# The first feed-forward stage: softmax normalisation ahead of the transposes, and a new order of TensorE's products

## The chip, the core and the metric

The kernel runs on one core of one Trainium2 chip. The core has a matrix engine (TensorE, PE in the rows; its weight loads are PEld), a vector engine (VectorE, DVE), a scalar engine (ScalarE, ACT), GpSimd (POOL) and a queue engine for transfers (SyncE, SP). Each works through its own list of instructions in order; they wait for one another by semaphores. The metric is the device time of one execution in microseconds, the median of several runs.

## The reference, cut to what matters

The program is four layers of cross attention and feed-forward on an input of 2 batches, 1024 tokens and 256 features. The change lies in the first "feed-forward" (`_L0_ffn_ref`), itself a transformer of two layers with local attention in 8 heads of 64 over windows of 128 tokens:

```
for l in range(2):
    h = shift_token(x)                              # half of the features one token later
    q, k, v = split(h @ wqkv[l])                    # 256 -> 3 x 512
    q, k = l2norm(q) * qs, l2norm(k) * ks; q, k = rotary_xpos(q, k)
    sim = 8 * q @ k^T                               # own window and the one before: 256 keys
    attn = softmax(where(mask, -max, sim))          # exp(...) / sum
    x = x + (attn @ v) @ wo
    h = layernorm(shift_token(x)) * lg + lb
    a, g = split(h @ w1 + b1)
    x = x + (a * gelu(g)) @ w2 + b2
```

## The kernel before

`l0_ffn` (L876) works on tiles of 128 tokens; with 16 tiles and two layers there are 32 tiles to pass. Every engine runs one `step(old, now, new, after)` per tile, and in it holds four tiles in different stages: `new` gets its projections q, k, v (`qkv`, L1065), squares, norms, rotation and transposes of q and k (`qk_transposed`, L1075); `now` gets attention from `scores` (L1083) to the layer norm's transposed input (`h2_transposed`); `old` gets the feed-forward, `ffn_up` in three pairs of 128-wide pieces, gelu and product (`gates` on ScalarE, `gated` on VectorE), and `ffn_down`; `after` gets its input transposed. Nothing but the code's order inside each `step` and the semaphores sets the schedule: there is no planner. In 30 of the steps `old`, `now` and `new` are all present.

Attention of one tile: `scores` writes four PSUM banks, two heads each. VectorE (`maxima`, L1387) adds the mask and takes the row minimum, pair by pair; ScalarE (`probs`, L1250) takes the exponential of each head and its row sum `den`. TensorE transposes the 16 blocks of exponentials (`probs_transposed`, L1097); VectorE copies two banks of them to SBUF (`copy_pT`, L1409), ScalarE the other two (L1259). `mixed` (L1105) multiplies them by v. The division by the row sums comes after that product: VectorE takes the reciprocals of all 8 heads (`reciprocals`, L1413), GpSimd spreads them to 512 columns (`widened`, L1015), TensorE transposes these in four blocks (L1109), ScalarE copies them (`copy_rdenT`, L1264), and VectorE multiplies them into the mixed heads on the way out of PSUM (`mix`, L1418). Then `attention_out` (L1121), `add_attention`, `shifted` (L1128: two products with a shift matrix), `shifted_stats` (L1436), whose second half waits for `shifted`.

Three places where an engine's order ties others together:

- `ffn_up(old, 2)` and `ffn_down(old, 0)` wait for `ff_ready`, which `gated` raises after `gates` of the pair. `ffn_up`'s third pair uses the bank of the first.
- ScalarE loads the table for gelu (`load_table(ACT.Gelu)`, L1309) after its last copy of the attention part, and the table for exp after the gates; each load is followed by a one-element activation.
- On VectorE `gated(old, 1)` (L1508) stands behind `shifted_stats(now)` (L1506), and in the second layer the statistics of a finished tile (`stats_of`, L1468) stand ahead of `copy_kT(new)` (L1518), which `scores` of the next step waits for.

## Time and profile before

| what | value |
|---|---|
| time, three runs | median 1713.56 us (1713.27 to 1715.69) |
| the profiled execution | 1716.55 us, span 1714.6 us |
| mean granted TensorE clock over the span | 0.907 |
| PE busy, 183 to 877 us (full steps of this stage) | 686.36 of 694.00 us, granted clock 1.00 |
| DVE, ACT, POOL busy in the same stretch | 498.47, 410.28, 185.36 us |

The profile has one line per group of instructions: start or count, engine, line of the kernel, operation, what it writes and reads, shape and type. Matmuls in fp32 are recorded as two each, so a group of 8 products in the code shows as 16 records. Ends of matmuls are modelled; the distance from one group's start to the next group's start is the firmer reading. A bracket `[idle before <-releaser]` at the end of a row gives how long the engine stood idle before it and which instruction released it.

### The profile page before, as it was taken

What the parts mean: (1) busy time and instruction counts of PE and PEld (TensorE: products, weight loads), DVE (VectorE), ACT (ScalarE), POOL (GpSimd) and SP (SyncE); (2) the same over time, 40 slices, a digit from 0 to 9 for tenths busy, and PEclk for the clock granted to TensorE, in tenths of its full rate; (3) what the DMA queues carried; (4) which work ended last, traced back from release to release, by engine and by line L of the source; (5) the groups of instructions that cost most, each with busy time, mean ns of one, the idle gap of its engine ahead of it and who ended that gap; (6) DMA issues with size and microseconds to landing.
All of it is one profiled execution on the core that took longest, in us unless ns stands there. A gap on an engine that the chain in (4) does not pass through costs nothing. (4 is left out here: it accounts for less than half of the span.)

```text
span 1714.6 us, 30492 instructions
## 1 busy us (share of the span) xinstructions
PE 1425.7 (83%) x9374; PEld 1143.5 (67%) x9375; DVE 1040.3 (61%) x2850; ACT 744.1 (43%) x1776; POOL 438.5 (26%) x474
## 2 busy tenths in 40 slices
PE   1987999999999999999997888199565699549992
PEld 1774677777777777777875557188442488438992
DVE  3425776767767777777765663667687576532223
ACT  0312555556555656655553342045286244112330
POOL 3312222222222223322321146111212100056321
PEclk9978999999999999999998899599785799669996
DMA  8000000000001000000005353430100000122104
GB/s 307 3 1 1 1 2 1 0 1 0 0 26 33 1 2 0 0 0 0 1 1 201 128 174 102 169 130 0 38 1 1 4 0 0 50 62 75 46 29 153
DMA packets 29224, 74.73 MB, mean 44 GB/s; under 512 B 7778, under 2 KB 13171, under 8 KB 27346
## 3 DMA queue, kind: packets, MB, share of 16 engines
q1 hardware_dynamic: 22322, 55.58, 8.8%
q0 software_dynamic: 6816, 18.14, 3.4%
q8 instruction: 38, 0.62, 0.1%
q14 instruction: 48, 0.39, 0.1%
HBM read 54.36 MB, written 20.88 MB: 44 GB/s over the span
## 5 line engine op out<-in xcount | busy, mean ns | idle before, releaser
L1069 PE MATMUL banks<-l_ffn_in_wqkv,l_ffn_hT 128*128 128x512 f32 x384 | 181.9, 611 | 0.8 <-ACT l_ffn_hT L1232 0.8
L1152 PE MATMUL banks<-l_ffn_h2T,l_ffn_in_w 128*128 128x128 f32 x1408 | 175.7, 277 | 0.0
L1152 PEld LDWEIGHTS banks<-l_ffn_h2T,l_ffn_in_w 128*128 128x128 f32 x1408 | 167.0, 192 | 7.4 <-issue 5.8
L1254 ACT ACTIVATE l_ffn_work<-l_ffn_work,l_ffn_att_bias 128x256 f32<-128x256 f32 x256 | 126.4, 495 | 76.6 <-DVE l_ffn_att_bias L1405 76.6
L1283 ACT ACTIVATE l_ffn_gate<-banks,l_ffn_layer_cols 128x128 f32<-128x128 f32 x160 | 51.7, 364 | 185.2 <-PE banks L1152 170.3
L1069 PEld LDWEIGHTS banks<-l_ffn_in_wqkv,l_ffn_hT 128*128 128x128 f32 x384 | 69.2, 193 | 75.6 <-issue 74.4
L1160 PE MATMUL banks<-l_ffn_in_w,l_ffn_ff 128*128 128x256 f32 (+1 forms) x384 | 107.8, 396 | 1.3 <-DVE l_ffn_ff L1458 0.5
L1018 POOL TENSOR_TENSOR l_ffn_rden_wide<-l_ffn_att_rden,ones 128x512 f32<-128x512 f32 x32 | 33.2, 1039 | 261.8 <-DVE l_ffn_att_rden L1416 261.8
L2396 DVE COPY l_plan_c_all<-l_ffn_in_w 128x1024 f32 x39 | 31.0, 794 | 102.3 <-PE banks L2330 90.2
L265 POOL TENSOR_TENSOR rstd<-mean_var,neg_half 128x1 f32 x48 | 26.3, 549 | 257.0 <-DVE mean_var L258 257.0
L1291 ACT ACT_TABLE_LOAD x68 | 87.2, 1283 | 1.2
L1092 PE MATMUL banks<-l_ffn_in_kT,l_ffn_qT 64*128 64x256 f32 x512 | 78.1, 397 | 1.7 <-DVE l_ffn_in_kT L1384 1.7
L2330 PEld LDWEIGHTS banks<-l_experts_rowT,l_plan_c_all 128*128 128x128 f32 x624 | 78.0, 197 | 2.0
L2330 PE MATMUL banks<-l_experts_rowT,l_plan_c_all 128*128 128x128 f32 x624 | 77.9, 280 | 0.0
L1160 PEld LDWEIGHTS banks<-l_ffn_in_w,l_ffn_ff 128*128 128x128 f32 (+1 forms) x384 | 62.8, 189 | 21.4 <-issue 10.6
L1101 PEld LDWEIGHTS banks<-ident,l_ffn_work 128*128 128x128 f32 x512 | 57.9, 142 | 27.3 <-issue 14.8
L2339 PE MATMUL banks<-l_ffn_in_w,l_experts_upT 128*128 x312 | 75.5, 386 | 0.4 <-issue 0.4
L1458 DVE SCALAR_TENSOR_TENSOR l_ffn_ff<-banks,l_ffn_layer_cols,l_ffn_gate 128x128 f32<-128x128 f32 x192 | 58.3, 344 | 26.2 <-ACT l_ffn_gate L1283 21.3
L1023 POOL TENSOR_TENSOR l_ffn_rstd<-l_ffn_ve,neg_half 128x1 f32<-128x1 f32 x32 | 20.1, 628 | 208.9 <-DVE l_ffn_ve L1442 208.9
L1008 POOL TENSOR_TENSOR l_ffn_rn<-l_ffn_ss,neg_half 128x8 f32<-128x8 f32 x32 | 52.6, 1643 | 78.9 <-DVE l_ffn_ss L1357 78.9
L1101 PE MATMUL banks<-ident,l_ffn_work 128*128 128x128 f32 x512 | 65.3, 277 | 6.3 <-ACT l_ffn_work L1254 6.3
L1092 PEld LDWEIGHTS banks<-l_ffn_in_kT,l_ffn_qT 64*128 64x128 f32 x512 | 60.7, 190 | 6.6 <-issue 1.2
(429 smaller groups left out, 3444.0 us busy)
## 6 DMA issues: line engine op xcount, KB each, us to landing
l_plan_rows<-l_plan_pairs SPq DMA_DIRECT2D x16, 512.0 KB, 7.9
l_ffn_in_w<-in_L_w SPq DMA_DIRECT2D x2, 4096.0 KB, 17.5
l_ffn_in_down<-in_L_down SPq DMA_DIRECT2D x1, 4096.0 KB, 14.0
l_plan_pairs<-l_plan_rows SPq DMA_DIRECT2D x4, 1024.0 KB, 7.0
l_plan_table<-l_plan_rows SPq DMA_DIRECT2D x8, 512.0 KB, 2.8
l_ffn_in_wqkv<-in_L_wqkv SPq DMA_DIRECT2D x1, 3072.0 KB, 12.6
l_ffn_in_w<-in_L_w SPq DMA_DIRECT2D x4, 640.0 KB, 12.3
x_res<-in_x SPq DMA_DIRECT2D x4, 512.0 KB, 5.3
```

Source lines behind the costliest of these rows:

```text
L1008: p.tensor_tensor(rn[:, m.b, HEADS:], ss[:, m.b, HEADS:], e.neg_half[:, 0:HEADS], ALU.pow).then_inc(s.norm_ready.sem, 1)
L1069: mm = pe.matmul(ps[:, (Q, K, V)[n], :], hT[:, m.b, m.odd, ch, 1 - ch:P + 1 - ch], wqkv[:, bass.ds(m.layer, 1), ch, n * INNER:(n + 1) * IN ...
L1092: mm = pe.matmul(ps[:, SCORES + 2 * g + n, half * 2 * P:(half + 1) * 2 * P], qT[own, m.b, j, :], flat(kT[own, m.b, j, :, :]), start=True, ...
L1101: mm = pe.transpose(ps[:, SCORES + j, n * P:(n + 1) * P], work[:, m.b, 2 * j + n // 2, (n % 2) * P:(n % 2 + 1) * P], e.ident[:])
L1152: mm = pe.matmul(ps[:, HIDDEN[pair], to:to + P], w1[:, ch, at:at + P], h2T[:, ch, m.b, :], start=(j % 2, n, ch) == (0, 0, 0), stop=ch == D ...
L1160: mm = pe.matmul(ps[:, DOWN, 0:D], ff[units(j), j, :], w2[units(j), bass.ds(m.layer, 1), j, :].rearrange("p l n -> p (l n)"), start=j == 0 ...
L1254: ex = nc.scalar.activation(work[:, m.b, slot, :], work[:, m.b, slot, :], ACT.Exp, bias=bias[:, m.b, slot:slot + 1], scale=-1.0, accum_out ...
L1283: g = nc.scalar.activation(gate[:, j, :], ps[:, HIDDEN[pair], of:of + P], ACT.Gelu, bias=cols[:, col:col + 1])
L1291: act.link(nc.scalar.activation(unused[:], zero, func))
L1458: ins = v.scalar_tensor_tensor(ff[own, j, :], ps[own, HIDDEN[pair], of:of + P], cols[own, col:col + 1], gate[own, j, :], ALU.add, ALU.mult)
L2330: mm = pe.matmul(ps[m.j][:, f * P:(f + 1) * P], up_w[:, m.j, at:at + P], rowT[:, m.j, ch, :], start=(f, ch) == (0, 0), stop=ch == DCH - 1, ...
L2339: mm = pe.matmul(ps[3 + m.j][:, 0:D], upT[:, m.j, f, :], down_weight(x, f), start=f == 0, stop=f == MCH - 1)
```

## The change

The exponentials themselves are multiplied by the reciprocals, before they are transposed. VectorE takes the reciprocals in four pairs of heads, each one pair behind the minima; GpSimd multiplies the four pairs (512 columns each, in place); TensorE's transposes of the exponentials wait for these products instead of the exponentials. The spread reciprocals, their four transposes, their copy and VectorE's multiplication go; the mixed heads are copied out of PSUM by ScalarE instead (`copy_oT`).

The order changes as well. On TensorE v is projected right after q and k, `ffn_up(old, 0)` stands between the transposed exponentials and the product with v, `attention_out` and `shifted` each stand one `ffn_up` pair later, and `qk_transposed` stands ahead of `ffn_down(old, 0)`. On VectorE `rotate_cos` and `norms` of the new tile stand ahead of the copies of the transposed exponentials. On ScalarE `copy_v` stands ahead of its copies of the transposed exponentials.

```diff
                 def step(old, now, new, after):          # GpSimd
                     if now:
-                        widened(now)
+                        scale_probs(now)
...
+                def scale_probs(m):
+                    for j in range(4):
+                        own = slice(2 * j, 2 * j + 2)
+                        p.wait_ge(s.rden_ready.sem, s.rden_ready.at(m.turn, 4 * (m.k - 1) + j + 1))
+                        p.tensor_tensor(work[:, m.b, own, :], work[:, m.b, own, :], rden[:, m.b, own].unsqueeze(2).broadcast_to((P, 2, 2 * P)),
+                                        ALU.mult).then_inc(s.scaled.sem, 1)
...
                 def probs_transposed(m):                 # TensorE
                     for j in range(4):
-                        pe.wait_ge(s.probs_ready.sem, s.probs_ready.at(m.turn, 4 * (m.k - 1) + j + 1))
+                        pe.wait_ge(s.scaled.sem, s.scaled.at(m.turn, 4 * (m.k - 1) + j + 1))
...
                 def mixed(m):
                     pe.wait_ge(s.pT_dve.sem, s.pT_dve.at(m.turn, 2 * m.k))
-                    pe.wait_ge(s.rden_wide.sem, s.rden_wide.at(m.turn, m.k))
-                    for j in range(4):
-                        mm = pe.transpose(ps[:, RDEN_T, j * P:(j + 1) * P], rden_wide[:, j * P:(j + 1) * P], e.ident[:])
-                    mm.then_inc(s.mixT_psum.sem, 1)
...
                         qkv(new, 1)
+                        qkv(new, 2)
                     if now:
                         probs_transposed(now)
-                    if new:
-                        qkv(new, 2)
-                    if now:
-                        mixed(now)
                     if old:
...
                         ffn_up(old, 0)
                     if now:
-                        attention_out(now)
+                        mixed(now)
                     if old:
                         ffn_up(old, 1)
                     if now:
-                        shifted(now)
+                        attention_out(now)
                     if old:
                         ffn_up(old, 2)
+                    if now:
+                        shifted(now)
+                    if new:
+                        qk_transposed(new)
+                    if old:
                         ffn_down(old, 0)
                     if after:
                         y_transposed(after)
-                    if new:
-                        qk_transposed(new)
...
-                def copy_rdenT(m):                       # ScalarE
+                def copy_oT(m):
+                    a.wait_ge(s.mixed_psum.sem, s.mixed_psum.at(m.turn, m.k))
+                    a.wait_ge(s.out_psum.sem, s.out_psum.at(m.turn, m.k - 1))
+                    nc.scalar.copy(flat(oT[:]), ps[:, MIXED, :]).then_inc(s.mix_ready.sem, 1)
...
                         low.then_inc(s.bias_ready.sem, 1)  # VectorE, maxima
+                        if j > 0:
+                            reciprocals(m, j - 1)
+                    reciprocals(m, 3)
...
                         maxima(now)
-                        copy_pT(now, 0)
-                        reciprocals(now)
-                        copy_pT(now, 1)
...
                         rotate_cos(new)
                         norms(new)
+                    if now:
+                        copy_pT(now, 0)
+                        copy_pT(now, 1)
+                    if new:
                         rotate_sin(new)
-                    if now:
-                        mix(now)
-                    if new:
                         rotate_sum(new)
```

TensorE, from the last four transposes of exponentials (L1101 before, L1100 after) to the product with `wo` (L1124, L1119), inside the loop over steps; `l_ffn_in_vv` is v, `l_ffn_h2T` the feed-forward's input. Before:

```order
L1101 MATMUL banks<-ident,l_ffn_work 128x128 x4
L1069 MATMUL banks<-l_ffn_in_wqkv,l_ffn_hT 128x512 x2
L1106 REGISTER_ALU
L1109 MATMUL banks<-ident,l_ffn_rden_wide 128x128 x4
L1117 MATMUL banks<-l_ffn_pT,l_ffn_in_vv 64x128 x16
L1152 MATMUL banks<-l_ffn_h2T,l_ffn_in_w 128x128 x8
L1122 REGISTER_ALU
L1124 MATMUL banks<-l_ffn_in_wo,l_ffn_oT 128x256 x4
```

The same place after:

```order
L1100 MATMUL banks<-ident,l_ffn_work 128x128 x4
L1147 MATMUL banks<-l_ffn_h2T,l_ffn_in_w 128x128 x8
L1105 REGISTER_ALU
L1112 MATMUL banks<-l_ffn_pT,l_ffn_in_vv 64x128 x16
L1147 MATMUL banks<-l_ffn_h2T,l_ffn_in_w 128x128 x8
L1117 REGISTER_ALU
L1119 MATMUL banks<-l_ffn_in_wo,l_ffn_oT 128x256 x4
```

The v projection has left this place (it stands ahead of the transposes), the four transposes of the reciprocals are gone, and between transposes and the product with v stands one pair of `ffn_up` alone.

TensorE, from the two shift products (L1130 and L1131 before, L1125 and L1126 after) to the next tile's input transposes (L1062, L1061); L1079 and L1078 are the transposes of q and k, L1160 and L1155 `ffn_down`. Before:

```order
L1130 MATMUL banks<-l_ffn_y,l_ffn_in_shift 128x128
L1131 MATMUL banks<-l_ffn_y,l_ffn_in_shift 128x128
L1147 ISA
L1152 MATMUL banks<-l_ffn_h2T,l_ffn_in_w 128x128 x6
L1158 REGISTER_ALU
L1160 MATMUL banks<-l_ffn_in_w,l_ffn_ff 128x256 x2
L1060 REGISTER_ALU
L1062 MATMUL banks<-ident,l_ffn_ys 128x128 x2
L1079 MATMUL banks<-ident,l_ffn_work 128x128 x8
```

After:

```order
L1147 MATMUL banks<-l_ffn_h2T,l_ffn_in_w 128x128 x6
L1125 MATMUL banks<-l_ffn_y,l_ffn_in_shift 128x128
L1126 MATMUL banks<-l_ffn_y,l_ffn_in_shift 128x128
L1078 MATMUL banks<-ident,l_ffn_work 128x128 x8
L1153 REGISTER_ALU
L1155 MATMUL banks<-l_ffn_in_w,l_ffn_ff 128x256 x2
L1058 ISA
L1059 REGISTER_ALU
L1061 MATMUL banks<-ident,l_ffn_ys 128x128 x2
```

Between the shift products and the first pair of `ffn_down` stood the six products of `ffn_up`'s third pair; now the eight transposes of q and k stand there.

ScalarE, from the exponentials (L1254 before, L1249 after) to the gates (L1283, L1278), in one step. Before:

```order
L1254 ACTIVATE l_ffn_work,l_ffn_att_den<-l_ffn_work,l_ffn_att_bias 128x256 x8
L1237 ACTIVATE l_ffn_pT<-banks 128x1024
L1262 COPY l_ffn_pT<-banks 128x512 x2
L1243 COPY l_ffn_in_vv<-banks 128x512
L1267 COPY l_ffn_rdenT<-banks 128x512
L1291 ACT_TABLE_LOAD
L1291 ACTIVATE l_ffn_unused<-zero_eps 128x1
L1283 ACTIVATE l_ffn_gate<-banks,l_ffn_layer_cols 128x128 x5
```

After:

```order
L1249 ACTIVATE l_ffn_work,l_ffn_att_den<-l_ffn_work,l_ffn_att_bias 128x256 x8
L1232 ACTIVATE l_ffn_pT<-banks 128x1024
L1238 COPY l_ffn_in_vv<-banks 128x512
L1257 COPY l_ffn_pT<-banks 128x512 x2
L1262 COPY l_ffn_oT<-banks 128x512
L1286 ACT_TABLE_LOAD
L1286 ACTIVATE l_ffn_unused<-zero_eps 128x1
L1278 ACTIVATE l_ffn_gate<-banks,l_ffn_layer_cols 128x128 x5
```

The copy ahead of the table load was that of the transposed reciprocals; it is now that of the mixed heads, which TensorE writes later.

## Rows read from the trace of the kernel before

**Rows 1.** Timeline of TensorE, one step: start, duration, engine, line, operation, records.

```profile
416.28 0.48 PE L1092 MATMUL banks<-l_ffn_in_kT,l_ffn_qT 64*128 64x256 f32 x1
...
425.63 0.60 PE L1109 MATMUL banks<-ident,l_ffn_rden_wide 128*128 128x128 f32 x4
426.16 1.97 PE L1117 MATMUL banks<-l_ffn_pT,l_ffn_in_vv 128*64 128x128 f32 x32
428.05 2.05 PE L1152 MATMUL banks<-l_ffn_h2T,l_ffn_in_w 128*128 128x128 f32 x16
429.94 1.89 PE L1124 MATMUL banks<-l_ffn_in_wo,l_ffn_oT 128*128 128x256 f32 x8
...
433.46 0.39 PE L1130 MATMUL banks<-l_ffn_y,l_ffn_in_shift 128*128 128x128 f32 x2
...
435.44 1.13 PE L1160 MATMUL banks<-l_ffn_in_w,l_ffn_ff 128*128 128x256 f32 x4
...
436.63 1.04 PE L1079 MATMUL banks<-ident,l_ffn_work 128*128 128x128 f32 x8
437.50 1.03 PE L1160 MATMUL banks<-l_ffn_in_w,l_ffn_ff 128*128 128x256 f32 x4
...
439.12 0.48 PE L1092 MATMUL banks<-l_ffn_in_kT,l_ffn_qT 64*128 64x256 f32 x1
```

**Rows 2.** Timeline of VectorE, the same step.

```profile
419.63 0.16 DVE L1390 TENSOR_SCALAR l_ffn_att_scale<-l_ffn_rn 128x2 f32<-128x2 f32 x1
...
423.41 0.19 DVE L1416 RECIPROCAL l_ffn_att_rden<-l_ffn_att_den 128x8 f32<-128x8 f32 x1
423.52 0.64 DVE L1411 COPY l_ffn_pT<-banks 128x512 f32<-128x512 f32 x1
424.07 1.23 DVE L1363 TENSOR_TENSOR l_ffn_work<-banks,l_ffn_in_rot 128x1024 f32<-128x1024 f32 x1
425.21 1.21 DVE L1356 TENSOR_REDUCE l_ffn_ss<-l_ffn_pT 128x16 f32<-128x1024 f32 x1
...
426.57 0.69 DVE L1368 TENSOR_TENSOR l_ffn_work<-banks,l_ffn_in_rot 128x512 f32<-128x512 f32 x1
...
434.10 0.30 DVE L1440 BATCH_NORM_STATS2 l_ffn_bn<-banks 128x6 f32<-128x128 f32 x1 [1.43 <-PE banks L1131]
...
434.78 0.61 DVE L1458 SCALAR_TENSOR_TENSOR l_ffn_ff<-banks,l_ffn_layer_cols,l_ffn_gate 128x128 f32<-128x128 f32 x2
```

**Rows 3.** Timeline of ScalarE, the same step.

```profile
419.78 0.19 ACT L1254 ACTIVATION_READ_ACCUMULATOR l_ffn_work<-l_ffn_work,l_ffn_att_bias 128x1 f32 x1
...
422.82 1.00 ACT L1237 ACTIVATE l_ffn_pT<-banks 128x1024 f32<-128x1024 f32 x1
...
426.34 0.59 ACT L1267 COPY l_ffn_rdenT<-banks 128x512 f32<-128x512 f32 x1
...
430.14 0.62 ACT L1283 ACTIVATE l_ffn_gate<-banks,l_ffn_layer_cols 128x128 f32<-128x128 f32 x2 [1.71 <-PE banks L1152]
...
436.20 1.28 ACT L1291 ACT_TABLE_LOAD   x1
...
437.88 0.37 ACT L1231 COPY l_ffn_hT<-banks 128x256 f32<-128x256 f32 x1 [0.18 <-ACT l_ffn_unused L1291]
```

**Rows 4.** Groups of GpSimd by line and form: count, busy us, mean ns.

```profile
L824 POOL TENSOR_TENSOR l_ffn_in_rot<-l_ffn_in_rot,l_ffn_in_qk_scale 128x512 f32<-128x512 f32 x4 | 4.9, 1265 | 39.4 <-ACTq L791 39.4
```

**Rows 5.** Timeline of all engines in a later stage, around 1241 us.

```profile
1240.54 0.43 DVE L3030 TENSOR_SCALAR l_ffn_scratch<-l_ffn_scratch 128x512 f32<-128x512 f32 x1 [1.25 <-ACT l_ffn_scratch L2997]
1241.05 1.04 POOL L3062 TENSOR_TENSOR l_ffn_quantised<-l_ffn_scratch,l_ffn_kept_magic 128x512 bf16<-128x512 f32 x1 [13.30 <-DVE l_ffn_scratch L3030]
1241.24 1.12 DVE L3030 TENSOR_SCALAR l_ffn_scratch<-l_ffn_scratch 128x512 f32<-128x512 f32 x1 [0.28 <-ACT l_ffn_scratch L2997]
```

**Rows 6.** Timeline of all engines, one step of the second layer.

```profile
710.45 0.39 PE L1130 MATMUL banks<-l_ffn_y,l_ffn_in_shift 128*128 128x128 f32 x2
...
714.77 0.69 DVE L1384 COPY l_ffn_in_kT<-banks 128x512 f32<-128x512 f32 x1
```

More of the change, by code:

```diff
@@ L1013, in q_norms @@
                      .then_inc(s.q_norm_ready.sem, 1)
-                def widened(m):
-                    p.wait_ge(s.rden_ready.sem, s.rden_ready.at(m.turn, m.k))
-                    p.wait_ge(s.mixT_psum.sem, s.mixT_psum.at(m.turn, m.k - 1))
-                    p.tensor_tensor(rden_wide[:].rearrange("p (h x) -> p h x", x=DH), rden[:, m.b, :].unsqueeze(2).broadcast_to((P, HEADS, DH)),
-                                    e.ones[:, 0:1].unsqueeze(2).broadcast_to((P, HEADS, DH)), ALU.mult).then_inc(s.rden_wide.sem, 1)
+                def scale_probs(m):
[4 more added lines that the diff above has]
+                                        ALU.mult).then_inc(s.scaled.sem, 1)
                 def shift_rstd(m):
@@ L1262, in copy_pT @@
                         nc.scalar.copy(flat(pT[:, m.b, 4 * j:4 * j + 4, :]), ps[:, SCORES + j, :]).then_inc(s.pT_act.sem, 1)
-                def copy_rdenT(m):
-                    a.wait_ge(s.mixT_psum.sem, s.mixT_psum.at(m.turn, m.k))
-                    a.wait_ge(s.mix_ready.sem, s.mix_ready.at(m.turn, m.k - 1))
-                    nc.scalar.copy(flat(rdenT[:]), ps[:, RDEN_T, :]).then_inc(s.mixT_ready.sem, 1)
+                def copy_oT(m):
+                    a.wait_ge(s.mixed_psum.sem, s.mixed_psum.at(m.turn, m.k))
+                    a.wait_ge(s.out_psum.sem, s.out_psum.at(m.turn, m.k - 1))
+                    nc.scalar.copy(flat(oT[:]), ps[:, MIXED, :]).then_inc(s.mix_ready.sem, 1)
                 def affine_h2T(m):
@@ L1302, in step @@
                         squares(new)
-                    if now:
-                        copy_pT(now)
                     if new:
@@ L1307, in step @@
                     if now:
-                        copy_rdenT(now)
+                        copy_pT(now)
+                        copy_oT(now)
                     load_table(ACT.Gelu)
@@ L1411, in copy_pT, with reciprocals @@
                     v.tensor_copy(flat(pT[:, m.b, 4 * j:4 * j + 4, :]), ps[:, SCORES + j, :]).then_inc(s.pT_dve.sem, 1)
[L1413 to L1422 removed]
+                def reciprocals(m, j):
+                    v.wait_ge(s.probs_ready.sem, s.probs_ready.at(m.turn, 4 * (m.k - 1) + j + 1))
+                    v.wait_ge(s.scaled.sem, s.scaled.at(m.turn, 4 * (m.k - 3) + j + 1))
+                    v.reciprocal(rden[:, m.b, 2 * j:2 * j + 2], den[:, m.b, 2 * j:2 * j + 2]).then_inc(s.rden_ready.sem, 1)
                 def add_attention(m):
@@ L1494, in step @@
                         norms(new)
+                    if now:
+                        copy_pT(now, 0)
+                        copy_pT(now, 1)
+                    if new:
                         rotate_sin(new)
-                    if now:
-                        mix(now)
-                    if new:
                         rotate_sum(new)
@@ L1524, in _ @@
                 layers(v, dve, lambda layer: None, first, step)
-        end(turns, *four, s.scores_psum, s.probs_ready, s.probsT_psum, s.bias_ready, s.pT_act, s.pT_dve, s.hid_psum, s.gate_ready, s.ff_ready)
+        end(turns, *four, s.scores_psum, s.probs_ready, s.rden_ready, s.scaled, s.probsT_psum, s.bias_ready, s.pT_act, s.pT_dve, s.hid_psum, s.gate_ready, s.ff_ready)
         end(HALF, s.ln_var, s.ln_rstd)
```

19 lines of the change are left out of this document (4 added, 15 removed).

## The prediction

> **What bounds the kernel now.** I read the busy shares by stretch first, then the timelines of TensorE, VectorE and ScalarE over one step, then GpSimd's groups. The stage of the change is a chain of equal steps. In one of them [rows 1] TensorE begins the scores at 416.28 and those of the next step at 439.12: a step is 22.84 us. None of TensorE's rows there carries a bracket of idle time: it sets the pace. The rows of VectorE and ScalarE [rows 2, 3] do carry brackets, and nearly all of these name TensorE as the releaser. So a saving counts in full where it is TensorE's, and nothing where it is another engine's; a cost counts where TensorE is made to wait. I write t for the time since a step's scores began (416.28 is t = 0), and walk through a step of the new order with the distances of the old one.
>
> **What TensorE is spared.** The four transposes of the widened reciprocals take 425.63 to 426.16: 0.53 us a step [rows 1]. What else went with them (the widening on GpSimd, a copy on ScalarE, a multiplication on VectorE) stood on engines with idle time. TensorE's other products are the same ones in another order.
>
> **First place: GpSimd's products, and the copies ahead of the product with v.** From scores to the end of the transposes of the exponentials TensorE has 9.35 us of work (416.28 to 425.63), the same in both orders, since v only changes places with the transposes; one pair of ffn_up follows (428.05 to 429.94, 1.89). TensorE would begin the product with v at t = 11.24.
>
> Do the transposes wait for GpSimd? Eight transposes take 0.87 (436.63 to 437.50 [rows 1]), so 16 take 1.75, and the first four want their product at t = 7.60, the last four at 8.91. The first reciprocal takes VectorE's place at 419.63 [rows 2] but needs ScalarE's row sum, ready at 419.97 (419.78 + 0.19 [rows 3]), t = 3.69. With 0.05 for a release (VectorE ended at 435.39, TensorE followed at 435.44 [rows 1, 2]) and 0.19 for the reciprocal it is done at 3.93, and GpSimd starts at about 4.0 (it followed VectorE by 0.08 at 1241.05 [rows 5]). A GpSimd product of 512 columns is not in this stage; the nearest rows are 1.04 us (one operand broadcast, as here [rows 5]) and 1.27 (both operands read in full [rows 4]). I take 1.04. Four back to back end at 8.2; the last two are held by their reciprocals a little, for the last exponentials end at about t = 6.9. The last product ends near 8.3, before 8.91. At 1.27 it would end at 9.1, 0.2 late, which the next wait swallows. So GpSimd costs nothing up to about 1.3 us a product.
>
> VectorE's minima of the third pair begin later by the reciprocal (0.11, from 423.41 to 423.52 [rows 2]) and by its wait for ScalarE: 419.63 becomes 420.02 + 0.11, 0.50 late at most, 0.11 at least. Part of it disappears in ScalarE's queue of exponentials; I take 0.30. The squares ended at 423.82, t = 7.54 [rows 3]; now 7.84. VectorE then goes on with rotate_cos (1.14, 424.07 to 425.21) and norms (1.36, 425.21 to 426.57), and only behind these come the two copies of transposed exponentials (0.55 and 0.64) [rows 2]: 7.89 + 1.14 + 1.36 + 0.55 + 0.64 = 11.58, and TensorE is released at 11.63. It was free at 11.24: **a wait of 0.39**. In the old order the copies stood ahead of rotate_cos. The bounds of 0.11 and 0.50 make it 0.20 to 0.59.
>
> **Second place: the gelu table.** The product with v takes 1.89 (426.16 to 428.05) and ends at 13.52. ScalarE sees it 0.20 later (429.94 to 430.14, [rows 1, 3]) and copies the mixed heads (0.59, as the copy at 426.34): 14.31. Only now may it load the gelu table. The load, its one-element activation and the wait behind it took 436.20 to 437.88, 1.68 [rows 3]: 15.99. Two gates take 0.62, VectorE's products 0.61 (434.78 [rows 2]), with two releases of 0.05: ffn_up's third pair may start at 17.32. TensorE has the second pair and the output product until then, 3.52 (429.94 to 433.46): free at 17.04, **a wait of 0.28**. Before, the load lay hidden under ffn_up's first pair: the gates at 430.14 waited for TensorE, not for the table.
>
> The Trainium skill prices a change of table higher (ScalarE: Activation LUTs, section What ACT_TABLE_LOAD costs): 1.28 us of load plus 1.38 of drain, 2.66 together. The trace shows 1.68 from the load to the next copy, so the row stands; by the page, an estimate, this wait would be 0.98 longer and the total some 29 us higher; with the row against it I give it no chance of its own.
>
> **Third place: the shift products.** They now stand behind ffn_up's third pair, and VectorE's order is unchanged: the second pair of gated stands behind the statistics that wait for the shift. That chain runs from 433.46 (shift) over 434.10 (statistics) and 434.78 (gated) to 435.44 (ffn_down): 1.98, and ended on VectorE's release [rows 1, 2]. Before, the third pair lay under it, 1.54 with its wait; its 12 records at the rate of 16 in 1.89 are 1.42, so it ran 0.12 longer than it had to. Now only the shift itself (4 records at the transposes' rate, 0.44) and the q and k transposes (0.87) lie under it: TensorE stands **0.67** before ffn_down. The third pair ends at 17.32 + 1.42 = 18.74, ffn_down begins at 20.72. The first of ffn_down and the input transposes follow (435.44 to 436.63, 1.19), then the rest (437.50 to 439.12, 1.62): the next scores at 23.53.
>
> **Sum.** Per step -0.53 - 0.12 + 0.39 + 0.28 + 0.67 = +0.69. Thirty steps have all three tiles present: +20.7. In the second layer the copy of the keys ends late: 714.77 + 0.69 against a shift at 710.45 [rows 6], with a release 5.06 behind it, whereas TensorE would be at the scores 4.79 behind it (1.98 + 1.19 + 1.62): 0.27 more in the 10 full steps that carry those statistics, +2.7. Two steps at the end and the start only save the transposes, -1.1. Together +22.3 us. The profiled execution took 1716.55 us, so 1738.9 on its terms; it stood 3.0 above the median, and on the median of 1713.56 the forecast is 1735.9.
>
> **Rivals.**
>
> *The copies, the table and the statistics are covered after all.* If VectorE's and ScalarE's chains are shorter than my rows make them, TensorE stays the bound. For it speaks that a wait of 0.3 or 0.4 is small against chains of four or five instructions; against it that each link is a measured distance, and that the third place is a whole chain read in one piece. It decides where the copies are done by t = 11.24, the first gates' products by 17.04 and the second's as the q and k transposes end. Then a step loses 0.65: 30 x 0.65 + 1.1 = 20.6 less, 1693.
>
> *Only the third wait is real.* Without the first two a step changes by -0.53 - 0.12 + 0.67 = +0.02, and with the second layer's 2.7 and the -1.1 the time is 1715.8, no change to be told.
>
> *VectorE is held by GpSimd.* In a later stage one and the same VectorE instruction took 0.43 us alone and 1.12 us when it began 0.19 into a GpSimd product; it ended 0.27 after that product [rows 5]. Here the reciprocals and a one-element copy fall inside GpSimd's products. The second reciprocal, at about t = 4.74, would end 0.27 after the first product (4.0 + 1.04 + 0.27 = 5.33) instead of at 4.93: the fourth pair of minima, the exponentials, the squares and the copies all come 0.40 later, and the first wait grows by 0.40: 30 x 0.40 = 12 more, 1747.9. Against it: these are two columns, not 512, and most VectorE work in that span reads PSUM. It decides where reciprocals last over 0.4 us. The Trainium skill states the mechanism (SBUF — State Buffer, section Who interferes with whom): VectorE and GpSimd share a pair of SBUF ports that one instruction holds to its end, and the other stands still; among VectorE's work this concerns copies and scalar operations from SBUF to SBUF and those with two SBUF inputs. The trace agrees with it in those two rows of 0.43 and 1.12.
>
> **How the numbers follow.** Forecast 60%, held by GpSimd 14%, only the third wait 12%, TensorE still the bound 12%, 2% for what I don't see. The forecast's own range: the first wait from 0.20 to 0.59, the second 0.1 either way, so -0.29 to +0.30 a step, 1727 to 1745. With the rivals on either side it goes from 1715 to 1750 and leaves out the fast case and little more. 0.2% is 3.4 us, about what a measurement can tell. Faster: the covered case, 12%. Within it: the third wait alone, 12%. Slower: the rest, 76%.
>
> **What would show it.** In the profile of the changed kernel the step should be 23.5 us, TensorE should show idle time before the product with v (released by VectorE's copy, about 0.4), before ffn_up's third pair (released by gated, about 0.3) and before ffn_down's first pair (about 0.7), and none before the transposes of the exponentials. GpSimd's four products should take near 1.04 each, the reciprocals below 0.2. Wrong would be: reciprocals of 0.5 or more, products above 1.3, a gelu load that no longer lies between the copy and the gates, or a step of 22.3 without brackets.

## The result and the profile after

The changed kernel takes 1753.38 us (median of 8 runs, 1752.31 to 1758.49), the kernel before 1713.41 beside it (8 runs, 1711.99 to 1715.69). The ratio is 1.0237, 95% interval 1.0224 to 1.0249. It is slower, as forecast, but by 40 us and not by 22; the time lies 3.4 above the upper end of the range (1750). The profiled execution took 1757.19, its span is 1755.4.

The same step as in [rows 1], in the trace of the changed kernel; TensorE's timeline (columns as there):

```profile
426.75 0.48 PE L1091 MATMUL banks<-l_ffn_in_kT,l_ffn_qT 64*128 64x256 f32 x1
...
434.35 1.91 PE L1100 MATMUL banks<-ident,l_ffn_work 128*128 128x128 f32 x16
436.10 1.95 PE L1147 MATMUL banks<-l_ffn_h2T,l_ffn_in_w 128*128 128x128 f32 x16
438.66 1.97 PE L1112 MATMUL banks<-l_ffn_pT,l_ffn_in_vv 128*64 128x128 f32 x32 [0.61 <-DVE l_ffn_pT L1408]
440.55 2.05 PE L1147 MATMUL banks<-l_ffn_h2T,l_ffn_in_w 128*128 128x128 f32 x16
...
444.33 1.60 PE L1147 MATMUL banks<-l_ffn_h2T,l_ffn_in_w 128*128 128x128 f32 x12
445.77 0.39 PE L1125 MATMUL banks<-l_ffn_y,l_ffn_in_shift 128*128 128x128 f32 x2
...
447.76 1.13 PE L1155 MATMUL banks<-l_ffn_in_w,l_ffn_ff 128*128 128x256 f32 x4 [0.51 <-DVE l_ffn_ff L1449]
...
450.57 0.48 PE L1091 MATMUL banks<-l_ffn_in_kT,l_ffn_qT 64*128 64x256 f32 x1
```

This step takes 23.82 (426.75 to 450.57) against 22.84 in [rows 1]. Of the three waits that were forecast, two carry a bracket: the product with v waits for VectorE's copies, ffn_down for `gated`. The second one is too small for a bracket and shows in the distance alone. The transposes of the exponentials (L1100) have no bracket: in this step GpSimd is in time. (At the turns of the loops it is not; see below.)

VectorE's timeline ahead of the product with v, where [rows 2] had the copies first:

```profile
434.85 1.23 DVE L1357 TENSOR_TENSOR l_ffn_work<-banks,l_ffn_in_rot 128x1024 f32<-128x1024 f32 x1 [0.87 <-ACT l_ffn_pT L1232]
435.99 1.21 DVE L1350 TENSOR_REDUCE l_ffn_ss<-l_ffn_pT 128x16 f32<-128x1024 f32 x1
...
437.32 1.28 DVE L1408 COPY l_ffn_pT<-banks 128x512 f32<-128x512 f32 x2
```

ScalarE's, the rows that answer to [rows 3]:

```profile
433.60 1.01 ACT L1232 ACTIVATE l_ffn_pT<-banks 128x1024 f32<-128x1024 f32 x1
...
440.74 0.58 ACT L1262 COPY l_ffn_oT<-banks 128x512 f32<-128x512 f32 x1 [3.81 <-PE banks L1112]
441.35 1.28 ACT L1286 ACT_TABLE_LOAD   x1
442.64 0.20 ACT L1286 ACTIVATE l_ffn_unused<-zero_eps 128x1 f32<-128x1 f32 x1
443.01 1.14 ACT L1278 ACTIVATE l_ffn_gate<-banks,l_ffn_layer_cols 128x128 f32<-128x128 f32 x4 [0.17 <-ACT l_ffn_unused L1286]
```

The squares end at 434.61, t = 7.86, where 7.84 was forecast. VectorE's next instruction starts 0.24 later, not 0.05, and its two copies take 1.28, not 1.19; TensorE starts 0.67 after it was free at t = 11.24. The 0.24 is not the same in every step. In the two steps beside this one the squares end at 411.01 and 458.47, and VectorE starts 0.03 and 0.12 later:

```profile
410.01 1.00 ACT L1232 ACTIVATE l_ffn_pT<-banks 128x1024 f32<-128x1024 f32 x1
411.04 1.23 DVE L1357 TENSOR_TENSOR l_ffn_work<-banks,l_ffn_in_rot 128x1024 f32<-128x1024 f32 x1 [0.65 <-ACT l_ffn_pT L1232]
...
457.47 1.00 ACT L1232 ACTIVATE l_ffn_pT<-banks 128x1024 f32<-128x1024 f32 x1
458.59 1.22 DVE L1357 TENSOR_TENSOR l_ffn_work<-banks,l_ffn_in_rot 128x1024 f32<-128x1024 f32 x1 [0.39 <-ACT l_ffn_pT L1232]
```

The trace has register instructions in VectorE's queue between the end of the squares and this multiplication: two in the step with 0.24 (at 434.64 and 434.75), one in the step with 0.12, none in the step with 0.03. The three steps take 23.81, 23.74 and 23.65.

The gelu load stands between the copy and the gates and takes 1.66 with its wait (441.35 to 443.01).

The whole stage can be laid out by the starts of the shift product: 32 of them, so 31 steps. From the first to the last it is 755.23 us after and 716.38 before, 38.85 more. The nine ordinary steps of the first layer's loop are 23.74 on average against 22.84; the four steps at the turns of the two loops took 25.23, 25.16, 23.94 and 23.92 before, and take 26.77, 26.73, 28.54 and 28.06 now; the one at the crossing of the layers went from 24.60 to 28.67. So there are two things to explain: why an ordinary step (one of those nine) loses 0.90 and not 0.69, and where the other 11 us come from, which the forecast did not have at all.

### The profile page after: what moved, and what is told of

Its sections match the earlier page's. It is cut to its first block and busy times, and to the rows that moved or that the text cites. A ratio compares the mean times of both kernels' runs of the same rounds, so it can differ in the third digit from the quotient of the medians.

```text
span 1755.4 us, 30491 instructions
## 1 busy us (share of the span) xinstructions
PE 1427.5 (81%) x9246; PEld 1132.7 (65%) x9247; DVE 1036.0 (59%) x2914; ACT 749.0 (43%) x1776; POOL 536.8 (31%) x570
## 5 line engine op out<-in xcount | busy, mean ns | idle before, releaser
L1147 PE MATMUL banks<-l_ffn_h2T,l_ffn_in_w 128*128 128x128 f32 x1408 | 182.7, 283 | 0.7
L1068 PE MATMUL banks<-l_ffn_in_wqkv,l_ffn_hT 128*128 128x512 f32 x384 | 176.6, 610 | 0.8 <-ACT l_ffn_hT L1227 0.8
L1017 POOL TENSOR_TENSOR l_ffn_work<-l_ffn_work,l_ffn_att_rden 128x512 f32<-128x512 f32 x128 | 131.1, 1043 | 142.7 <-DVE l_ffn_att_rden L1413 142.6
L1249 ACT ACTIVATE l_ffn_work<-l_ffn_work,l_ffn_att_bias 128x256 f32<-128x256 f32 x256 | 126.9, 497 | 88.9 <-DVE l_ffn_att_bias L1399 88.0
L1155 PE MATMUL banks<-l_ffn_in_w,l_ffn_ff 128*128 128x256 f32 (+1 forms) x384 | 107.6, 396 | 16.2 <-DVE l_ffn_ff L1449 16.2
L1155 PEld LDWEIGHTS banks<-l_ffn_in_w,l_ffn_ff 128*128 128x128 f32 (+1 forms) x384 | 62.9, 189 | 37.8 <-DVE l_ffn_ff L1449 23.7
L1112 PE MATMUL banks<-l_ffn_pT,l_ffn_in_vv 128*64 128x128 f32 x1024 | 64.7, 280 | 20.0 <-DVE l_ffn_pT L1408 20.0
L1100 PEld LDWEIGHTS banks<-ident,l_ffn_work 128*128 128x128 f32 x512 | 59.3, 145 | 33.5 <-POOL l_ffn_work L1017 19.5
L1100 PE MATMUL banks<-ident,l_ffn_work 128*128 128x128 f32 x512 | 67.8, 283 | 11.5 <-POOL l_ffn_work L1017 11.3
L1278 ACT ACTIVATE l_ffn_gate<-banks,l_ffn_layer_cols 128x128 f32<-128x128 f32 x160 | 48.5, 367 | 65.7 <-PE banks L1147 60.6
L1091 PE MATMUL banks<-l_ffn_in_kT,l_ffn_qT 64*128 64x256 f32 x512 | 74.2, 395 | 2.2 <-ACT l_ffn_qT L1243 1.3
```

Of the source, the lines that this page charges most:

```text
L1017: p.tensor_tensor(work[:, m.b, own, :], work[:, m.b, own, :], rden[:, m.b, own].unsqueeze(2).broadcast_to((P, 2, 2 * P)), ALU.mult).then_i ...
L1068: mm = pe.matmul(ps[:, (Q, K, V)[n], :], hT[:, m.b, m.odd, ch, 1 - ch:P + 1 - ch], wqkv[:, bass.ds(m.layer, 1), ch, n * INNER:(n + 1) * IN ...
L1091: mm = pe.matmul(ps[:, SCORES + 2 * g + n, half * 2 * P:(half + 1) * 2 * P], qT[own, m.b, j, :], flat(kT[own, m.b, j, :, :]), start=True, ...
L1100: mm = pe.transpose(ps[:, SCORES + j, n * P:(n + 1) * P], work[:, m.b, 2 * j + n // 2, (n % 2) * P:(n % 2 + 1) * P], e.ident[:])
L1112: mm = pe.matmul(ps[n * DH:(n + 1) * DH, MIXED, j * P:(j + 1) * P], vv[:, m.b, c, h * DH:(h + 1) * DH], pT[:, m.b, 2 * slot_of(h) + c, :], ...
L1147: mm = pe.matmul(ps[:, HIDDEN[pair], to:to + P], w1[:, ch, at:at + P], h2T[:, ch, m.b, :], start=(j % 2, n, ch) == (0, 0, 0), stop=ch == D ...
```

## Experiments on the three waits

Each group of runs has its own runs of the kernel before beside it, so ratios are the firmer numbers. Mean steps are those of the first layer's nine ordinary ones.

**Copies first.** VectorE's order as before the change:

```diff
                     if now:
                         maxima(now)
+                        copy_pT(now, 0)
+                        copy_pT(now, 1)
...
                         norms(new)
-                    if now:
-                        copy_pT(now, 0)
-                        copy_pT(now, 1)
```

> The changed kernel with one thing undone: VectorE makes its two copies of transposed exponentials ahead of the tables, rotate_cos and norms again. Theory: the wait of TensorE before the product with v (0.67 us in the changed kernel's steps) goes in every one of 30 steps, 20 us, and the wait of 2.93 us at the crossing of the layers, where the tables stood ahead of the copies, with it: about 1753 - 20 - 3 = 1730. Rival: rotate_cos and norms, now behind the copies, are late for the rotation and with it for the products of q and k or for gated, and VectorE's whole chain is what sets the step: the time stays within 5 us of 1753.

Measured: 1728.93, ratio 1.0082 (1.0055 to 1.0109). The step is 23.14 on average, 0.60 less, and 0.68 less in the one shown (23.82 to 23.14). The crossing went from 28.67 to 23.87. The rival falls: nothing that now stands behind the copies made TensorE wait as long as before.

**Last gate first.**

```diff
-                        shifted_stats(now)
...
                         gated(old, 1)
+                    if now:
+                        shifted_stats(now)
```

> The changed kernel with one thing moved: VectorE multiplies the last gate of the step ahead of the statistics of the shift, not behind them. Theory: ffn_down no longer hangs on the chain from the shift over the statistics (1.99 us in the changed kernel, 0.67 of it idle), 30 x 0.67 = 20 us: about 1733. Rival: the statistics come as much later, and what hangs on them (the rstd of GpSimd, ScalarE's normalized rows, the inputs of the next ffn_up) makes TensorE wait in another place: within 5 us of 1753.

Measured: 1736.09, ratio 1.0115 (1.0094 to 1.0135). The step is 22.97, 0.77 less. The rival is half right in one place: in the second layer two of every three ordinary steps stay at about 23.6, since there the later statistics push back the copy of the keys (below).

**Table first.**

```diff
-                        copy_oT(now)
                     load_table(ACT.Gelu)
+                    if now:
+                        copy_oT(now)
```

> The changed kernel with one thing moved: ScalarE loads the gelu table ahead of its copy of the mixed heads, so that the load lies under TensorE's product with v. Theory: the second wait (forecast 0.28, measured 0.16 of TensorE before ffn_up's third pair) goes: 30 x 0.16 to 0.28 = 5 to 8 us, about 1747. Rival: what that wait lets go the third one takes, since the output product and the shift then hang on a copy that comes later or no earlier: 1753 within 2.

Measured: 1746.69, ratio 1.0186 (1.0169 to 1.0203). The step is 23.47, 0.27 less.

**All three.**

> All three moves together (copies of transposed exponentials first, gelu table ahead of the copy of the mixed heads, last gate ahead of the shift's statistics). Theory: the three waits add up and go together; a step is then what TensorE has to do, 23.73 - 0.67 - 0.16 - 0.67 = 22.2 us, and the time 1753 - 30 x 1.50 - 3 = about 1705, under the kernel before (1713). Rival: the moves uncover one another (VectorE is the bound behind all three): the sum of the single gains is not reached by more than 10 us.

Measured: 1705.75, ratio 0.9959 (0.9941 to 0.9978): 0.4% faster than the kernel before. The step is 22.10, and the three single gains add up to it: 0.60 + 0.77 + 0.27 = 1.64 = 23.74 - 22.10. TensorE in a step of this kernel:

```profile
463.01 1.97 PE L1112 MATMUL banks<-l_ffn_pT,l_ffn_in_vv 128*64 128x128 f32 x32
464.91 2.05 PE L1147 MATMUL banks<-l_ffn_h2T,l_ffn_in_w 128*128 128x128 f32 x16
...
468.52 1.50 PE L1147 MATMUL banks<-l_ffn_h2T,l_ffn_in_w 128*128 128x128 f32 x12
469.86 0.39 PE L1125 MATMUL banks<-l_ffn_y,l_ffn_in_shift 128*128 128x128 f32 x2
...
471.18 1.03 PE L1155 MATMUL banks<-l_ffn_in_w,l_ffn_ff 128*128 128x256 f32 x4
```

No bracket is left in this step. Two groups are also shorter than in the step above: the third pair of ffn_up runs 1.34 to the shift (468.52 to 469.86) where it ran 1.44 (444.33 to 445.77), and ffn_down's first group is a row of 1.03 where it was 1.13. Both follow a stop there and none here. So a stop ahead of these two groups costs 0.10 beyond its bracket: the third wait was 0.67 of idle time and gave back 0.77; the second was 0.17 (444.33 less the 444.16 at which the output product would have ended, with 3.61 for pair and output product as here) and gave back 0.27. The product with v does not show this: in the step shown it stood 0.67 and gave back 0.68.

**The old order of TensorE.** The changed kernel with the copies first, and on TensorE the products from the transposed exponentials to the shift in their old order. The projection of v and the transposes of q and k keep their new places:

```diff
                         probs_transposed(now)
+                    if now:
+                        mixed(now)
                     if old:
...
                         ffn_up(old, 0)
                     if now:
-                        mixed(now)
+                        attention_out(now)
                     if old:
                         ffn_up(old, 1)
                     if now:
-                        attention_out(now)
+                        shifted(now)
                     if old:
                         ffn_up(old, 2)
-                    if now:
-                        shifted(now)
```

> The changed kernel with VectorE's copies first (1728.9) and, on TensorE, the product with v ahead of ffn_up's first pair and the third pair behind the shift again, as in the kernel before; the first product of q, k, v still ahead of the transposes. It shows what the new order of TensorE itself is worth. Theory: the third wait (0.67) is covered by the third pair, but the product with v comes 1.89 earlier, before the last copies of transposed exponentials are done (transposes end at t = 9.35, the last copy about 0.8 later): a step near 22.2 + 0.8 = 23.0, and with the turns of the loops about 1725 to 1729. Rival: ScalarE's copy of the mixed heads, which now has less under it, is late for the output product too: over 1735.

Measured: 1730.40, ratio 1.0101 (1.0084 to 1.0117), a step of 22.99. Where the wait is now, in TensorE's timeline:

```profile
424.92 1.91 PE L1100 MATMUL banks<-ident,l_ffn_work 128*128 128x128 f32 x16
427.65 1.97 PE L1112 MATMUL banks<-l_ffn_pT,l_ffn_in_vv 128*64 128x128 f32 x32 [0.82 <-ACT l_ffn_pT L1257]
```

Only the wait behind the transposes is left, 0.82 of the forecast 0.8, and a copy of ScalarE ends it. With the copies first alone, an ordinary step of the old order (22.99) is a little shorter than one of the new (23.14); over the whole kernel the two can't be told apart (1.0101 and 1.0082, with intervals that overlap). With the gate and the table moved as well the new order comes to 22.10; the old one with these two moves was not run.

**GpSimd's price.** In the kernel with three moves (and the 75 memsets of the next section), each product in two halves:

```diff
-                        p.tensor_tensor(work[:, m.b, own, :], work[:, m.b, own, :], ...
+                        for h in (2 * j, 2 * j + 1):
+                            last = p.tensor_tensor(work[:, m.b, h:h + 1, :], work[:, m.b, h:h + 1, :], ...
```

> The kernel with three moves and 75 memsets (1694.1), each of GpSimd's four products cut into two of 256 columns: more time on GpSimd, nothing else. Two products of 512 columns end 2.04 after they begin; a 256-column sum of GpSimd takes 0.72, so two halves about 1.35 to 1.44 in place of 1.04. Theory (products cost nothing up to about 1.3): the last product, which ended 0.58 before TensorE came to it, ends 1.2 to 1.6 later and TensorE waits 0.6 to 1.0 a step: 1694 + 18 to 30 = 1712 to 1724. Rival: GpSimd has more room, because the reciprocals and not its own work set its pace: 1694 to 1698.

Measured: 1693.69, ratio 0.9878 (0.9851 to 0.9904), against 1694.05 (0.9894, 0.9873 to 0.9915) without the cut. The halves were cheaper than expected: eight back to back took 4.61 us, 0.58 each, so 1.15 a product and not 1.4, and the 1712 to 1724 of the theory did not come. The step stayed at 22.10. That a product of 1.15 costs nothing is shown; the limit of 1.3 was not reached.

## Experiments on the turns of the loops

At a turn of the second layer's loop VectorE stands idle for nothing that the profile shows. Its timeline in the changed kernel:

```profile
770.75 0.16 DVE L1467 TENSOR_TENSOR mean_var<-mv,zero_eps 128x2 f32 x1
774.06 0.28 DVE L1384 TENSOR_SCALAR l_ffn_att_scale<-l_ffn_rn 128x2 f32<-128x2 f32 x2 [3.15 <-issue]
```

and in the kernel before, at a turn of the first layer and of the second:

```profile
278.81 0.28 DVE L1390 TENSOR_SCALAR l_ffn_att_scale<-l_ffn_rn 128x2 f32<-128x2 f32 x2 [2.91 <-issue]
...
649.48 0.28 DVE L1390 TENSOR_SCALAR l_ffn_att_scale<-l_ffn_rn 128x2 f32<-128x2 f32 x2 [0.64 <-issue]
```

The long gap was there before, but only in the first layer; the change brought it to the second. In the changed kernel TensorE pays for it through GpSimd: VectorE's reciprocals come late, GpSimd's products with them, and the transposes of the exponentials, which have no bracket in an ordinary step, wait four times. TensorE at the second layer's other turn, where VectorE stood 3.38:

```profile
678.23 0.66 PE L1100 MATMUL banks<-ident,l_ffn_work 128*128 128x128 f32 x4 [1.66 <-POOL l_ffn_work L1017]
679.22 0.66 PE L1100 MATMUL banks<-ident,l_ffn_work 128*128 128x128 f32 x4 [0.34 <-POOL l_ffn_work L1017]
680.55 0.66 PE L1100 MATMUL banks<-ident,l_ffn_work 128*128 128x128 f32 x4 [0.67 <-POOL l_ffn_work L1017]
681.55 1.11 PE L1100 MATMUL banks<-ident,l_ffn_work 128*128 128x128 f32 x4 [0.34 <-POOL l_ffn_work L1017]
```

The queue that brings instructions tells the same. Transfers from 630 to 770 us, the second layer's loop, in the changed kernel (queue, packets, MB, share):

```profile
q14 instruction: 6, 0.05, 0.1%
```

In the same stretch of the kernel before that queue has no row: it brings nothing. That q14 serves VectorE is read from the times: another of its packets starts at 771.89, inside VectorE's idle time of 3.15, and VectorE goes on at 774.06. It moved 0.39 MB in 48 packets in the whole kernel before, 8 KB a packet. The Trainium skill (Runtime: NRT & Kernel Launch, section Instruction fetch mechanics) says that fetching runs ahead in sequence only, and that a taken branch to a place outside the fetched blocks waits for a DMA. The trace agrees in kind, with 2.8 to 3.4 us idle at the turns where this queue has packets; the page's block of 16 KiB is what the other instruction queue, q8, brings (0.62 MB in 38 packets), but not q14, and for it the measured 8 KB decides.

The loop is 23 instructions longer than before. To tell length from place, one-column memsets were put on VectorE into 15 us in which it waits, long before the stage. They do nothing but move what follows:

```diff
                 v.tensor_scalar(ngtop[:], ps[2][:, P:P + BATCH], -1.0, None, ALU.mult).then_inc(s.max_ready.sem, 1)
+                for n in range(62):
+                    v.memset(pad[:, n:n + 1], 0.0)
```

**The kernel before, moved by 62.**

> The kernel before with 62 one-column memsets on VectorE put into its idle 15 us around 104 to 119 us, before the feed-forward begins, and nothing else. They move all later VectorE instructions by 62 places. In the kernel before VectorE stands idle 2.9 us at both turns of the first layer's loop and only 0.6 us at both turns of the second layer's, and the instruction queue brings nothing in the second. Theory: what decides is where a loop lies against the pieces of 8 KB (0.39 MB in 48 packets) in which instructions arrive; a loop that touches one piece more does not stay in the engine's store and is fetched again at each turn. Moved by 62, the two loops should change roles: 0.6 us in the first layer, about 3 in the second, and the time within 4 us of 1713. Rival: the length of the loop or what the layer does decides; then 2.9 and 0.6 stay where they were.

One run, 1715.26. The roles changed: the four turns take 22.84, 22.84, 27.26 and 27.16 where they were 25.23, 25.16, 23.94 and 23.92. VectorE at the second layer's first turn:

```profile
644.57 0.28 DVE L1393 TENSOR_SCALAR l_ffn_att_scale<-l_ffn_rn 128x2 f32<-128x2 f32 x2 [3.12 <-issue]
```

The same instructions, in the same order, stall or don't by where they stand. Length as the sole cause falls.

**The changed kernel, moved by 86.**

> The changed kernel with 86 one-column memsets on VectorE in the same idle time. Theory of the pieces: the second layer's loop, which stood idle 3.38 and 3.15 us at its turns, drops to 0.65, and the two steps there from 28.5 and 28.1 us to about 24: 1753 - 8.5 = 1745; the first layer's loop may fit too (open from what is known), then 2 x 3 less, 1739. Rival (the loop grew, 23 instructions more per turn, and no longer fits wherever it lies): 3.2 us stay and the time stays at 1753.

Measured: 1750.93, ratio 1.0220 (1.0203 to 1.0237). The second layer's turns fell to 25.54 both, with 0.66 and 0.64 idle; the first layer's rose to 27.80 and 27.76, with 4.02 and 3.97 idle. One pair was mended; the other, which the expectation left open, got longer, so the 1745 was not reached.

**The kernel with three moves, moved by 75.**

> The kernel with all three moves (copies first, gelu table first, last gate first: 1705.8) and 75 memsets in VectorE's idle time. Theory of the pieces: the turns of the second layer's loop lose about 3.1 us each (steps of 25.89 become 22.74), those of the first, if its loop fits too, 2.4 each: 1705.8 - 6.3 - 4.8 = 1694.7, at most 1699.5 if one alone fits. Rival (length decides): 1705.8 within 2.

Measured: 1694.05, ratio 0.9894 (0.9873 to 0.9915). Both layers are mended: 22.10, 22.10, 23.38 and 23.35 at the turns, against 24.51, 24.43, 25.89 and 25.89. VectorE at the second layer's first turn:

```profile
629.92 0.28 DVE L1388 TENSOR_SCALAR l_ffn_att_scale<-l_ffn_rn 128x2 f32<-128x2 f32 x2 [0.61 <-issue]
```

**Both kernels without the long gap at any turn**, the changed one moved by 75, the one before by 30.

> The changed kernel with 75 memsets in VectorE's idle time, the number at which both loops stayed in store in the kernel with the three moves. Theory of the pieces: the turns of the first layer (steps of 26.77 and 26.73) become ordinary steps of 23.7, those of the second (28.54 and 28.06) 25.5 as with 86 memsets: 1753 - 6 - 5.6 = 1742. That is what of the slowdown came from the code's place, about 11 us; the rest, some 28 us against the kernel before, are the three waits and the crossing of the layers. Rival: the place counts for less here, since TensorE already waits at those turns for other things: over 1747.

Measured: 1743.64, ratio 1.0158 (1.0136 to 1.0181); the turns are 24.19, 24.12, 25.53 and 25.49.

> The kernel before with 30 memsets in the same idle time, so that by the theory of the pieces both of its loops stay in store. The two steps of 25.2 in the first layer become 22.84, the second layer stays at 23.93: 1713.4 - 4.7 = 1708.7. Rival: 30 places are too few or too many, one loop still straddles a piece more: 1713 within 2, with 2.9 or 3.1 us of idle time at the turns of one of the loops.

Measured: 1708.21, ratio 0.9960 (0.9944 to 0.9977); the turns are 22.84, 22.84, 23.93 and 23.92.

In all these runs queue q14 agrees: from one turn to the next of a loop with a long gap it brings five packets, of a loop without one none.

So the place of the code costs the changed kernel 110.10 - 99.33 = 10.8 us at its four turns, and cost the one before 98.25 - 93.53 = 4.7. Of the 40 us, 6 are this difference, and come from where the longer code lies, not from what it computes.

**Keys first.** In the kernel with three moves and 75 memsets, in the second layer:

```diff
+                    if new:
+                        copy_kT(new)
                     if old and old.closes and old.q > 0:
                         stats_of(old.i, old.q - 1)
-                    if new:
-                        copy_kT(new)
```

> The kernel with three moves and 75 memsets (1694.1), and in the second layer VectorE's copy of the keys ahead of the statistics of the output rows. There TensorE waits 0.36 for that copy and the steps of two of four quarters are 22.74 in place of 22.10. Theory: with the copy first they are 22.10 too: about 8 steps x 0.63 = 5 us, 1689. Rival: the addition after ffn_down, which the statistics now push back, holds the next pair: 1694 within 2.

Measured: 1692.95, ratio 0.9868 (0.9845 to 0.9891). The ordinary steps of 22.74 became 22.10 as expected, but the turns went from 23.38 and 23.35 to 23.72 and 23.68 and the steps behind the loop grew too; from the second shift to the last it is 670.35 against 672.68 (the first step, 23.59 against 21.89, was also 23.53 in the kernel with the halved products, and is left out). Of the 5 us, 2.3 arrived. That the growth elsewhere comes from the keys is not shown: the kernel with the halved products, whose keys were not moved, has 23.67 and 23.64 at these turns and 23.65 in the last step too, and against it, 674.58 from the second shift to the last, 4.2 arrived. Its ratio is the lowest of all, but its interval overlaps those of the two kernels at 1694.

## Why the prediction was right or wrong

**TensorE spared: -0.65 forecast, -0.74 measured** (22.84 to 22.10 with all three waits gone). The third pair of ffn_up takes 1.34 and not 1.42: the rate of 16 records in 1.89, from the first pair, was too slow for it.

**GpSimd free: right up to what was tried.** The group of the products, and VectorE's reciprocals, in the changed kernel (count, busy us, mean ns, idle time ahead):

```profile
L1017 POOL TENSOR_TENSOR l_ffn_work<-l_ffn_work,l_ffn_att_rden 128x512 f32<-128x512 f32 x128 | 131.1, 1043 | 142.7 <-DVE l_ffn_att_rden L1413 142.6
...
L1413 DVE RECIPROCAL l_ffn_att_rden<-l_ffn_att_den 128x2 f32<-128x2 f32 x128 | 21.2, 165 | 46.5 <-ACT l_ffn_work L1249 36.4 <-POOL l_ffn_work L1017 10.1
```

A product takes 1043 ns, the 1.04 of [rows 5]. In the step shown first the last of the four ended at t = 8.36, where 8.3 was forecast. The sign "no wait before the transposes" holds in the ordinary steps alone; at the turns of the loops GpSimd's products came late, behind VectorE. The reciprocals take 165 ns and are not held, so the rival of VectorE behind GpSimd falls here: what [rows 5] showed of a scalar operation on 512 columns did not happen to a reciprocal of two. Size and operation both differ, and no run parts them.

**First wait: 0.39 forecast, 0.60 measured, 0.67 in the step shown. This term was mis-sized.** The squares were placed within 0.02, in part by luck, since the 0.30 behind it was a value chosen between 0.11 and 0.50; the chain behind them was the right one. But from the end of the squares to VectorE's next start 0.05 was priced, and 0.24 passed in the step shown. This is not a price of ScalarE and VectorE as a pair, for the same two instructions lay 0.03 and 0.12 apart in the steps beside it; it goes with the register instructions that VectorE's queue still had to pass, and the brackets of the three steps follow it (0.61, 0.45 and 0.53). And the two copies, read one by one in [rows 2], took 0.09 more as a pair. Both measured values lie above the bounds of 0.20 to 0.59, the mean by 0.01.

**Second wait: 0.28 forecast, 0.27 measured.** The row of 1.68 for the table held (1.66). That the sum hit is partly luck: TensorE stood only 0.17, because the second pair and the output product took 3.61 and not 3.52; the 0.10 that the third pair loses behind a stop, which the forecast did not have, made up the rest. The Trainium skill's 2.66 (ScalarE: Activation LUTs, section What ACT_TABLE_LOAD costs) did not come about: by it the wait would have been about 1 us longer.

**Third wait: 0.67 forecast, 0.77 measured.** The chain from the shift to ffn_down was 1.99 where 1.98 was read. What was missing is the 0.10 that the first group loses behind a stop.

An ordinary step thus lost -0.74 + 0.60 + 0.27 + 0.77 = 0.90 in place of 0.69, or some 6 us over 30 steps.

**The keys of the second layer: +2.7 forecast, nothing measured.** The copy was late as said, and cost nothing. TensorE there, in the changed kernel:

```profile
716.21 0.39 PE L1125 MATMUL banks<-l_ffn_y,l_ffn_in_shift 128*128 128x128 f32 x2
...
721.39 2.03 PE L1091 MATMUL banks<-l_ffn_in_kT,l_ffn_qT 64*128 64x256 f32 x16
723.35 1.13 PE L1068 MATMUL banks<-l_ffn_in_wqkv,l_ffn_hT 128*128 128x512 f32 x2
```

The scores begin 5.18 behind the shift against 4.80 in the step shown first, but they then take 1.96 to the next product and not 2.35 (426.75 to 429.10, where the last group of ffn_down stands among them). I had taken the first row of the scores for the end of ffn_down. Only in the kernels with the gate moved does the copy bind: 0.36 of idle time, and steps of 22.74 or 23.6.

**The steps taken for ordinary: 0 forecast beyond the sum, about 11 us measured.** This is the step of the prediction that took the time out of its range (without these 11 us the time would lie inside it): thirty steps were counted as the one that was read. The turns of the loops cost 8.2 more than four ordinary steps' share ((110.10 - 98.25) - 4 x 0.90); 6.1 of that is the place of the code, shown by the two kernels without the long gap. The other 2 stay without it: there the product with v waits 0.88 and 0.79 at the first layer's turns and 1.06 and 1.07 at the second's, where an ordinary step has 0.45 to 0.61, and at the second's two of the transposes wait 0.33 to 0.36 each. No run takes this part by itself. In the trace of the kernel before the idle rows of 2.9 and 0.6 were there to be read, and the question what a longer loop does to them was not asked.

The crossing of the layers cost 3.2 beyond 0.90. VectorE and TensorE there, in the changed kernel:

```profile
527.92 3.42 DVE L1324 TENSOR_TENSOR l_ffn_in_rot<-l_ffn_in_rot,l_ffn_in_qk_scale 128x512 f32<-128x512 f32 x4
```

```profile
535.18 3.68 PE L1112 MATMUL banks<-l_ffn_pT,l_ffn_in_vv 128*64 128x128 f32 x32 [2.93 <-DVE l_ffn_pT L1408]
538.79 3.17 PE L1147 MATMUL banks<-l_ffn_h2T,l_ffn_in_w 128*128 128x128 f32 x16
```

The tables of the rotation, which stood behind the copies, now stand ahead of them with rotate_cos and norms. The whole diff shows it (the line stands in a gap of the diff printed ahead); I followed rotate_cos and norms and missed the line above them. The product with v waits 2.93 and then runs at the lower clock: 3.68 where it takes 1.97. TensorE by stretch (length, busy us, granted clock, DMA share, GB/s): an ordinary step, a turn of the second layer, a stretch around the crossing, and in it the product with v:

```profile
426.75:450.57 23.82, 22.71 (x158) 1.00 0.00 0
661.42:689.96 28.54, 25.02 (x158) 0.94 0.00 1
513.50:542.20 28.70, 25.30 (x157) 0.88 0.10 37
535.18:538.79 3.61, 3.61 (x33) 0.50 0.00 0
```

So these two stops, 2.93 in one piece and 3.01 in four, cost more than themselves: part of what followed ran at 1.2 GHz in place of 2.4. The shorter stops of the first layer, up to 1.07, left the clock at 1.00. With the copies first the wait is gone and the crossing takes 23.87. That run moves the copies ahead of the tables, rotate_cos and norms together; the tables alone were not tried.

The parts add up: 31 x 0.90 + 8.2 + 3.2 = 39.3, against 38.85 between the shifts. The closeness is in part an average: the 18 ordinary steps lose 0.80 to 0.98 each, but the eight others at the ends of the layers between 0.07 and 2.07. Among these are the first and the last (21.03 to 23.10 and 23.55 to 23.62), so the -1.1 that was forecast for the start and the end did not come.

## What to carry to other kernels

Read more than the best step: list the distance from one turn to the next over the whole stage, and price each kind of step (turn of a loop, crossing of layers) by its own rows, with every instruction that a moved one is moved past. Don't carry the price of one release over to another: read it at the same two instructions, in several steps. A group behind a stop may cost more than the bracket. When a change alters the number of instructions in a loop, look at the idle rows at its turn; moving the code by some cheap instructions in idle time was worth 0.4% (0.9960) for the kernel before. The three moves turned the loss of 2.4% into a gain of 0.4%, and the memsets made that 1.1%.

## What the runs showed of the hardware

- A loop of VectorE costs 2.8 to 4.0 us of idle time at its turn, or at most 0.7, with the same instructions, by where it lies in the instruction stream. The changed kernel's first loop has the long gap with 0 and with 86 memsets ahead of it, and not with 75. With the gap, q14 brings five packets of 8 KB a turn; without, none. What makes a place good is not shown: the pieces of 8 KB in the expectations are a theory that fits these runs.
- Between the end of ScalarE's squares and VectorE's multiplication behind them lay 0.03, 0.12 or 0.24 us (steps at 411, 458 and 434 us), with none, one or two register instructions of VectorE's queue between.
- TensorE's granted clock was 0.50 from 535.18 to 538.79, behind a stop of 2.93 us: the product with v took 3.68 us there, and 1.97 at 1.00.
- The third pair of ffn_up and ffn_down's first group took 0.10 more when they began behind a stop (1.44 and 1.34; 1.13 and 1.03). The product with v, behind 0.67 of idle time, did not.
- A GpSimd product of 256 columns with one operand broadcast took 0.58 back to back, one of 512 columns 1.04.
